# Second attention: the third parts of the next block's operands are sent after the third group's maxima

### What does this kernel compute?

```python
qkv = x @ Wqkv + bqkv
q, k, v = ...                       # b, 16 heads, 512 tokens, 8
q = _apply_rope(q, cos, sin)
k = _apply_rope(k, cos, sin)
scores = jnp.einsum('bhqd,bhkd->bhqk', q, k) * scale
attn = jax.nn.softmax(scores, axis=-1)
out = jnp.einsum('bhqk,bhkd->bhqd', attn, v)
return out.transpose(0, 2, 1, 3).reshape(b, s, dim) @ Wout + bout
```

### Which lines change?

Two keys of the table `STACK` move: the transfers of the third part of the queries (side 0) from step -22 to -19, and those of the keys (side 1) from -21 to -18. Each entry has one slot, hence two transfers of 64 KB. Since the maxima of group 2 of the block ahead are sent at its step 12, which is -20 for the next block, the four transfers now stand behind them instead of ahead of them.

```diff
@@ -1391,7 +1391,7 @@
     FIRST_PART, SECOND_PART = (-40, -37), (-36, -35)
     REST, THIRD_PART = (-39, -37), (-35, -34)
     STACK = {-32: (0, 0, (0, 1, 2)), -27: (1, 0, (0, 3, 5)), -25: (0, 1, (3, 4)), -23: (1, 1, (1, 4)),
-             -22: (0, 2, (5,)), -21: (1, 2, (2,))}
+             -19: (0, 2, (5,)), -18: (1, 2, (2,))}
     SHIFTS = -4
     BIAS_V, BIAS_Y = -27, 45
```

### What does the profiler show before the change?

The page is one execution under the profiler, slowest core; times in us unless marked ns, Lnnn a source line. Parts: engine busy times, 40 slices in busy tenths (PEclk is TensorE's granted clock), DMA queues, the critical chain, the costliest instruction groups (busy, mean ns, idle before and its releaser), DMA issues. The chain is left out here.

```text
span 2739.3 us, 73521 instructions
## 1 busy us (share of the span) xinstructions
PE 2091.0 (76%) x26748; PEld 1209.4 (44%) x26748; DVE 2009.4 (73%) x5295; ACT 1554.3 (57%) x2872; POOL 1280.2 (47%) x1131
## 2 busy tenths in 40 slices
PE   4998989898989897611157738888888888888587
PEld 3776767676767776500023312232222222322354
DVE  4677767676777766588746737888888888887698
ACT  4666656565656564100023327787777777778587
POOL 5666666566666764003576367433323333231122
PEclk9999999999999999555579958999999999999899
DMA  4233333333323321000122223211222112220001
GB/s 115 68 79 73 79 72 72 72 73 72 77 70 76 81 70 45 3 0 22 43 90 93 81 50 65 47 25 25 31 34 33 24 25 30 33 34 2 13 24 34
DMA packets 105850, 140.77 MB, mean 51 GB/s; under 512 B 24950, under 2 KB 80150, under 8 KB 105239
## 3 DMA queue, kind: packets, MB, share of 16 engines
q1 hardware_dynamic: 99350, 123.37, 20.9%
q0 software_dynamic: 6144, 12.60, 1.6%
HBM read 26.55 MB, written 16.78 MB: 16 GB/s over the span
## 5 line engine op out<-in xcount | busy, mean ns | idle before, releaser
L1822 DVE TENSOR_REDUCE d_nmax_<-d_s_ 128x2 bf16<-128x1024 f32 x512 | 615.0, 1223 | 141.7 <-PE d_s_ L1984 139.0
L1733 ACT ACTIVATE d_pT_<-d_t_ 128x512 f32<-128x512 f32 x1024 | 558.1, 600 | 181.7 <-PE d_t_ L1996 174.9
L268 POOL TENSOR_TENSOR a_other<-a_other,a_rope 128x512 f32<-128x512 f32 x256 | 323.9, 1287 | 374.9 <-DMA a_other<-a_raw 374.5
L2009 PE MATMUL d_o_<-d_pT_,d_v_ 128*32 128x256 f32 x4096 | 331.7, 409 | 0.2 <-ACT d_pT_ L1733 0.2
L1996 PE MATMUL d_t_<-d_qs_,d_ks_ 49*128 49x512 bf16 x1024 | 209.7, 406 | 91.7 <-ACT d_pT_ L1733 41.1
L336 ACT ACTIVATE a_pT<-a_t 64x384 f32<-64x384 f32 x512 | 248.7, 486 | 19.1 <-PE a_t L588 7.5
L476 DVE RECIPROCAL a_rden<-a_o 128x512 f32<-128x512 f32 x64 | 214.7, 3355 | 48.7 <-PE a_o L601 48.7
L460 DVE TENSOR_REDUCE a_nmax<-a_s 128x4 bf16<-128x384 f32 x256 | 130.7, 552 | 144.9 <-PE a_s L565 144.5
L299 ACT COPY a_v<-a_proj 128x512 f32<-128x512 f32 x128 | 75.1, 587 | 284.0 <-PE a_proj L499 284.0
L1984 PE MATMUL d_s_<-d_ks_,d_qs_ 48*128 48x512 bf16 x1024 | 209.5, 405 | 18.1 <-DVE d_nmax_ L1822 12.8
L1996 PEld LDWEIGHTS d_t_<-d_qs_,d_ks_ 49*128 49x128 bf16 x1024 | 49.9, 93 | 326.1 <-ACT d_pT_ L1733 215.6
(11 more groups left out here) (267 smaller groups left out, 4736.8 us busy)
## 6 DMA issues: line engine op xcount, KB each, us to landing
a_other<-a_raw SPq DMA_DIRECT2D x512, 128.0 KB, 2.3
d_qs_<-d_part_ SPq DMA_DIRECT2D x192, 64.0 KB
d_ks_<-d_part_ SPq DMA_DIRECT2D x192, 64.0 KB
a_xpre<-x SPq DMA_DIRECT2D x16, 256.0 KB, 3.7
a_xres<-x SPq DMA_DIRECT2D x16, 256.0 KB, 3.6
c_w_<-e_w SPq DMA_DIRECT2D x16, 256.0 KB
c_xs_<-sorted_x SPq DMA_DIRECT2D x16, 256.0 KB, 2.7
sorted_x<-c_xs_ SPq DMA_DIRECT2D x16, 256.0 KB, 2.0
```

What stands on the lines that cost most here:

```text
L268: nc.gpsimd.tensor_tensor(other[s % 2][:, side, :], other[s % 2][:, side, :], rope[:, 1, :], ALU.mult).then_inc(rope2_done, 1)
L1733: nc.scalar.activation(pT[kt][pair][:, a, :], t_bank(j, turn)[:], ACT.Exp).then_inc(t_read, 1)
L1822: nc.vector.reduce_max(out, s_bank(unit, e)[:], AX_X, negate=True).then_inc(s_read, 1)
L2009: ins = nc.tensor.matmul(o_ps[HC * i:HC * (i + 1), cols], v[e.k][:, kt, g * GH + i, :], pT[kt][i // 2][:, i % 2, cols], start=(kt, half) = ...
```

### How long did it take before?

| what | before |
| --- | --- |
| time, median of 3 runs | 2718.3 us (2716.83 to 2718.5) |
| the profiled execution's own time | 2741.17 us |
| its span | 2739.3 us |
| mean granted TensorE clock | 0.89 of full speed |
| busy in the span: PE, DVE, ACT, POOL | 76%, 73%, 57%, 47% |

### What was expected?

The prediction took TensorE's thirteen waits (34.4 us) for maxima behind stack transfers in the DMA rings as the bound. Terms 14.9 + 23.5 + 8.4 = 46.8 us, taken as 36 for the median, gave 2718.3 - 36 = 2682 us, range 2665 to 2710.

### Faster or slower?

Change in run time: -1.2%.

The changed kernel takes 2683.91 us (median of 4 executions, 2675.26 to 2684.81), against 2717.57 us before (median of 4, 2700.66 to 2718.5). The ratio is 0.9884, with a 95% interval of 0.984 to 0.9927. The forecast was 2682 us. Its profiled execution took 2675.26 us with a span of 2673.5 us, 65.9 us less than the profiled one of before.

A forecast was written before the change was run, and what follows sets the result against it.

The forecast's parts named there:

- Point 1: SP's queue: without four transfers ahead, group 2's maxima are issued 1.35 us earlier; SP's added 1.3 us wait costs nothing.
- Point 2: DMA rings: with fourteen transfers ahead instead of eighteen, maxima find them empty 3.6 us earlier; TensorE's 2.34 us wait vanishes.
- Point 3: Stack transfers: last lands at +23.0 us after group 1's maxima turn, next block's unit 0 needs it at +24.8; cover 1.8.
- Point 4: Second attention's blocks: vanished waits and clock falls are worth 14.9 + 23.5 + 8.4 = 46.8 us of the profiled execution.
- The lower bound of bare waits, 32.4 us: TensorE's waits for the maxima: if the clock falls stay, only bare waits go, 34.4 - 2 = 32.4 us.
- The term of 8.4 us: Remaining three waits for the maxima, 2.92, 4.24 and 3.22 us, 10.4 together, less 2 left in the longest.
- Point 5: Whole kernel: the profiled execution is 22.9 us above the median, so 24 to 47 us gain; middle, 36, taken.
- The sign that I had named for an error here: Profiled execution against median: the former drops by 47 us and the median by much less.
- Only SP's issuing: SP's queue: maxima land only 1.35 us earlier, 17.6 us gained in the profiled execution, about 2702 us; chance 0.08.
- The wait moves to the stack: Unit 0's scores: late stack transfers bring 1 to 2 us of new wait a block, about 2703 us; chance 0.13.
- Slower: Unit 0's scores: stack lands over 4.7 us later than reckoned, each further microsecond costs 13 us; chance 0.06.
- A trait of the profiled execution: Timed runs: they have no wait for the maxima, so 2716 us comes out; chance 0.09.

The follow-up runs named there:

- e2: Changed kernel with the keys' two third-part transfers put back ahead of the maxima of group 2, only the queries' two behind: 2698.08 us.
- e3: Changed kernel with eight small 1 KB transfers issued by SP ahead of the maxima of group 2, so these are issued late: 2692.27 us.
- e4: Changed kernel with the four moved transfers left out from block 2 on: 2679.23 us.
- e5: Changed kernel with the keys' second parts also moved, so eight stack transfers follow the maxima of group 2 instead of four: 2686.71 us.
- e8: Kernel before, in its old order, with the twelve middle blocks written out instead of looped: 2683.64 us.
- e1: The changed kernel measured once more, nothing altered: 2684.43 us.
- e6: Changed kernel with the four moved transfers put behind the maxima of group 3 instead of group 2: 2856.79 us.
- e11: The kernel before, unchanged, measured and profiled again: 2725.2 us.
- e7: Changed kernel with its twelve middle blocks written out instead of six turns of a loop: 2662.84 us.

### Why was the prediction right?

**Point 1, SP.** Right: the maxima are issued 0.03 us behind their turn, and nobody queues behind SP's new wait. The four transfers behind them took up to 3.8 us of issuing instead of 2.5, at no cost.

**Point 2, the rings.** Right, and the step on which all hangs. The wait is gone in every block but the first two; with two transfers back (e2) it comes back at 0.7 to 1.5 us, and with late issue into empty rings (e3) the release is 1.1 us behind the issuing instead of 5.7. The size is less sure than the cause: by the same sum e2 should have waited 0.5 us a block, and it waited 0.7 to 1.5. It is not the number of transfers ahead alone: the eight of 1 KB in e3 add nothing to the 1.1 us. For the block with the wait of 4.24 us I kept 2 us; the changed kernel has 2.00 there. The Trainium skill (DMA: Bandwidth & Descriptors, the table of costs under "Anatomy of one DMA — SWDGE (gpsimd) path") puts the fixed cost of a transfer issued by GpSimd at about 2.0 us. The prediction used that figure for transfers that SP issues. These measure less in e3: 1.1 us from the end of issuing the fourth, and 1.7 us with that transfer's own issuing, a fourth of 2.27 us.

**Point 3, the stack.** Right that it is covered: no wait for the stack in the changed kernel, and e4 gains nothing by leaving it out. The traffic ends at 1921.4, 20.9 us behind the turn of group 1's maxima, and unit 0 comes at +24.9, where I had +24.8. The landing at +23.0 was too late by about a microsecond, as far as e5 tells. Part of that is the 2.3 us between the end of traffic and the release, which I carried over from the kernel before: in e5 the traffic of one block ends at about 1997.0 and the release is at 1998.7, 1.7 us later. The rest stays open; no row shows the landing in the changed kernel itself, where nobody waits for it.

**Point 4, the worth of a wait.** The sum of 46.8 us came out, and its terms less well. The periods from one turn of group 2's maxima to the next, in all profiles of both kernels, give this:

| blocks | prediction | first profile of each | mean of four of before less mean of two of changed |
| --- | --- | --- | --- |
| without a jump | 14.9 | 15.6 | 17.9 |
| with a jump | 23.5 | 22.7 | 17.0 |
| the first two and the last | 8.4 | 11.5 | 10.9 |
| together | 46.8 | 49.8 | 45.8 |

The 15.6 are 272.51 less the 256.96 of the five blocks that now stand in their place (four of 51.52 and one of 50.88), the 22.7 are 302.25 - 279.59. The errors of the terms cancel, and that the sum comes within 1 us of the mean is partly luck. One sentence was wrong: the bare wait does not pass through whole. The first block of the earlier trace rows waited 2.76 us and lost 2.2; about 0.5 us of each wait for the maxima is absorbed (e8). Since I took most losses from the periods of blocks, the sum suffers little, 0.5 us in each of the blocks with a jump. The lower bound of bare waits, 32.4 us, is too high by some 6 us for the same reason. The term of 8.4 us was made of bare waits, without their falls of the clock, and is the one that came out too small. That the falls of the clock go with the waits holds: behind the place of step 16 the changed kernel shows one, at the 2.00 us that are left, and the others stand at the start and at the jumps.

**Point 5, from the profiled execution to the median.** This was a choice between bounds, and its reason was wrong where it could be seen. Of the 22.9 us, 13 or so lay outside the second attention, so they took nothing off the sum. The sign that I had named for an error here was seen in part: the profiled execution dropped by 65.9 us, 49.8 of them in the second attention and 16.0 outside it, and the median by 33.7. The medians differ by 34 us in the first comparison and by 45 in that of e1. All executions taken together give 2721.11 us for before (37 of them) and 2684.43 for the changed kernel (10), 36.7 us apart. The number that I gave, 36, agrees with that, and the sum of 46.8 with the profiled executions. But 36 was the middle between two bounds, without a mechanism behind it, so that 2682 came within 2 us of 2683.91 is luck; what was worked out is a gain between 24 and 47 us. What the faster executions of before do otherwise would say which is the better measure, and it stays open.

**The rivals.** Only SP's issuing: refuted by e2 and e3. The wait moves to the stack: true as a mechanism, seen in e3 and e5, and not reached by the change. Slower: seen in e6, at 11.5 us a block. A trait of the profiled execution: refuted by the medians.

### What carries over to other kernels?

Here a small transfer that someone waits for was as late as the bulk issued ahead of it on the same queue. Read it in three rows: when it was ready, when it was issued, and until when the stretch moves bytes at its full rate. If the last is what the release follows, put the bulk behind it, as much as its own reader's due time allows, and work out that time too: here there were 2 to 3 us of cover, and eight steps too many cost 172 us.

Where some blocks have a wait by chance and others have not, the blocks themselves are the experiment. Comparing their periods priced the waits with their falls of the clock at 46.8 us in all, where more executions gave 45.8. The parts were off by up to 6.5 us: not every wait is followed by a fall (eleven of thirteen in one execution, eleven of fourteen in e11), and one execution is a small sample of them.

### What did the hardware show that I had not expected?

What a short wait of TensorE costs depends on where it stands. One of 0.52 us for the maxima makes a block of 51.52 us out of 51.47 (e8), and one of 0.53 us for the stack, at the scores three steps later, one of 52.23 out of 51.52 (e5). One of 9.5 us costs 11.5 to 12.5 (e6). Four transfers issued into empty rings release TensorE 1.1 us behind the end of issuing, nine times within 0.1 us (e3). The same stack transfers run at 66 to 76 GB/s in most blocks and at 80 to 106 in a few; the profile shows no cause. The jump back in the loop costs five blocks 279.59 - 5 x 51.52 = 22 us, 4.4 us each, and 5.5 us each in e1 (285.04); writing the blocks out removes it (e7, 51.46 us a block).
